# Where the keys and values of a cross-attention are made, and when the expert stage asks for its rows

## What was changed

Keys of all batches are made in period 0: in each step TensorE does one product of 128x512 into `cbank` (two steps make one of 32 groups), ScalarE copies every group to one of four stages, and SyncE stores it to `kT_dram`. `w_kv`'s key half (1 MB) is loaded at the start, to where `x_tok` lies later. Values are made in periods 1 and 2: in each step two products of 128x128 stand where `warm` stood, ScalarE copies them in the order shown, SyncE stores a half of a 128-row tile each four steps and loads the context for them. Period 3 keeps `warm`. In the cross-attention keys and values of a batch are loaded from DRAM (1 MB each) two batches ahead; the key and value products and their copies are gone, and the places of the query products change. In period 0 the step loops of TensorE, ScalarE and SyncE are written out. In the expert stage `m_xs` and the bias of block `i` are asked before the wait for block `i - 2`; the weights stay behind it, and the bias has a slot per block.

```
-        X_MID = {0: ("k", 0), 1: ("k", 2), 2: ("k", 3), 3: ("q", 0), 4: ("q", 2), 5: ("v", 0), 6: ("v", 2)}
-        X_LATE = {0: ("k", 1), 2: "xt", 3: ("q", 1), 4: ("q", 3), 5: ("v", 1), 6: ("v", 3)}
+        X_MID = {2: "xt", 4: ("q", 1), 5: ("q", 2), 6: ("q", 3)}
+        X_LATE = {3: ("q", 0)}
...
+            sp.dma_start(wk_front[:, :, :], dr["w_xkv"][:, :, 0:XI]).then_inc(in_wk, 16)
...
+            def value_half(c, i, h):
+                n = (NS // 2) * c + i
+                sp.wait_ge(v_copied, 8 * n + 4 * h + 5)
+                sp.dma_start(v_rows[bass.ds(n, 1), :, h * 512:(h + 1) * 512].rearrange("o p c -> (o p) c"), v_stage[:, h, :])\
+                  .then_inc(v_stored[h], 16)
+            def value_context(n, h):
+                sp.dma_start(v_ctx[:, h], ctx_t[:, bass.ds(n, 1)].rearrange("p o k c -> p (o k) c")).then_inc(v_in[h], 16)
...
+            for h in range(2):
+                value_context(0, h)
...
+                if s == 1:
+                    for j in range(4):
+                        sp.wait_ge(k_stored[j], 16 * 8)
+                    sp.dma_start(wv_front[:, :, :].rearrange("p (k c) d -> p k c d", k=KD),
+                                 dr["w_xkv"][:, :, XI:2 * XI].rearrange("p k (c d) -> p k c d", d=D)).then_inc(in_wv, 16)
...
-                    def load_rows(i):
+                    def load_rows(i, values=False):
                         for u in range(2):
                             sp.wait_ge(hc_ready, 4 * (NS * s + 2 * i + u) + 1)
                             sp.dma_start(bc[:, u], src[bass.ds(2 * i + u, 1)].broadcast_to([P, 2, CC]))\
                               .then_inc(bc_loaded[u], 16)
+                            if values:
+                                value_half(s - 1, i - 1, u)
+                                value_context((NS // 2) * (s - 1) + i, u)
                     load_rows(0)
                 if s >= 2:
                     move_x2(s - 2)
-                if s < NCH:
+                if s == 0:
+                    def store_keys(g):
+                        m, c = g // 4, g % 4
+                        sp.wait_ge(k_copied, g + 1)
+                        sp.dma_start(kT_dram[2 * c:2 * c + 2, :, m, :].rearrange("b p c -> p b c"),
+                                     k_stage[:, g % 4, :].rearrange("p (b c) -> p b c", b=2)).then_inc(k_stored[g % 4], 16)
+                    for i in range(1, NS // 2):
+                        load_rows(i)
+                        for g in range(4 * (i - 1), 4 * i):
+                            store_keys(g)
+                    for g in range(4 * (NS // 2 - 1), 4 * (NS // 2)):
+                        store_keys(g)
+                elif s <= 2:
+                    with sp.Fori(1, NS // 2) as i:
+                        load_rows(i, True)
+                    for h in range(2):
+                        value_half(s - 1, NS // 2 - 1, h)
+                        if s == 1:
+                            value_context(NS // 2, h)
+                elif s < NCH:
                     with sp.Fori(1, NS // 2) as i:
                         load_rows(i)
...
+            for h in range(2):
+                sp.wait_ge(v_stored[h], 16 * (NTILE + 1))
+            for j in range(2):
+                sp.dma_start(x_kT[:, j], kT_dram[j]).then_inc(x_k[j], 16)
+                sp.dma_start(x_v[:, j], v_dram[j].rearrange("h p c -> p h c")).then_inc(x_vs[j], 16)
...
+                nxt, other = b.near(1).index, 1 - b.slot
+                plan_x.wait_full(sp, ("s", NH - 1), b.near(-1))
+                sp.dma_start(x_kT[:, other], kT_dram[bass.ds(nxt, 1)].rearrange("o p m c -> (o p) m c")).then_inc(x_k[other], 16)
+                plan_x.wait_full(sp, ("o", NP // 2 - 1), b.near(-1))
+                sp.dma_start(x_v[:, other], v_dram[bass.ds(nxt, 1)].rearrange("o h p c -> (o p) h c")).then_inc(x_vs[other], 16)
...
+            expert, block_at = {}, {}
+            def load_weights(i):
+                sp.dma_start(w_1[:, KD * (i % 2):KD * (i % 2) + KD, :], dr["w_1"][:, bass.ds(expert[i] * KD, KD), :]).then_inc(m_w1[i % 2], 16)
             for i in range(NBLK):
+                expert[i] = sp.value_load(blk_tab[0:1, 0, i:i + 1], min_val=0, max_val=NE - 1)
+                block_at[i] = sp.value_load(blk_tab[0:1, 1, i:i + 1], min_val=0, max_val=NROWS // S - 1)
+                if i == 0:
+                    load_weights(0)
+                    sp.wait_ge(m_sent, 16 * NTILE)
+                sp.dma_start(w["xs"][:, i], blocks[bass.ds(block_at[i], 1)].rearrange("o p h d -> (o p) h d")).then_inc(m_x[i], 16)
+                sp.dma_start(w["b1"][:, i, :], dr["b_1"][bass.ds(expert[i], 1), :].rearrange("o (m p) -> p (o m)", p=P),
+                             allow_slow_non_contiguous=True).then_inc(m_b1[i % 3], 16)
                 if i >= 2:
                     sp.wait_ge(m_hid, 4 * (i - 1))
-                expert = sp.value_load(blk_tab[0:1, 0, i:i + 1], min_val=0, max_val=NE - 1)
-                block_at = sp.value_load(blk_tab[0:1, 1, i:i + 1], min_val=0, max_val=NROWS // S - 1)
-                sp.dma_start(w_1[:, KD * (i % 2):KD * (i % 2) + KD, :], dr["w_1"][:, bass.ds(expert * KD, KD), :]).then_inc(m_w1[i % 2], 16)
-                if i == 0:
-                    sp.wait_ge(m_sent, 16 * NTILE)
-                sp.dma_start(w["xs"][:, i], blocks[bass.ds(block_at, 1)].rearrange("o p h d -> (o p) h d")).then_inc(m_x[i], 16)
-                if i >= 3:
-                    sp.wait_ge(m_gel, 4 * (i - 2))
-                sp.dma_start(w["b1"][:, i % 3, :], dr["b_1"][bass.ds(expert, 1), :].rearrange("o (m p) -> p (o m)", p=P),
-                             allow_slow_non_contiguous=True).then_inc(m_b1[i % 3], 16)
+                if i >= 1:
+                    load_weights(i)
...
+                def values_out(i, u):
+                    if u % 4 == 0:
+                        act.wait_ge(v_stored[u // 4], 16 * ((NS // 2) * (s - 1) + i + 1))
+                    act.wait_ge(v_full, TC * (s - 1) + 8 * i + u + 1)
+                    act.activation(v_stage[:, u // 4, (u % 4) * P:(u % 4 + 1) * P], cbank[u % 2][:, P:2 * P], ACT.Copy)\
+                       .then_inc(v_copied, 1)
...
                         if s < NCH and not (last and u == 7):
                             decay_of(j + 1, u + 1)
+                        if s in (1, 2):
+                            if not first or u >= 2:
+                                values_out(i - (u < 2), (u - 2) % 8)
+                            if not first or u:
+                                save(j - 1, u - 1)
...
+                        if s in (0, 3):
+                            save(j, u)
+                        if s == 0 and u % 2 == 0 and j:
+                            keys_out(j // 2 - 1)
...
+                def keys_out(g):
+                    act.wait_ge(k_full, g + 1)
+                    if g >= 4:
+                        act.wait_ge(k_stored[g % 4], 16 * (g // 4))
+                    act.activation(k_stage[:, g % 4, :], cbank[g % 2][:, :], ACT.Copy).then_inc(k_copied, 1)
...
+                if s == 0:
+                    keys_out(TC // 2 - 1)
+                if s in (1, 2):
+                    save(TC - 1, 7)
+                    for u in (6, 7):
+                        values_out(NS // 2 - 1, u)
...
+                def stateless(j, u, first=False):
                     pe.wait_ge(st_copied, TC * (s - 1) + j + 1)
+                    if s in (1, 2) and not first:
+                        pe.wait_ge(v_copied, TC * (s - 1) + j)
...
+                def values(i, u):
+                    if s == 1 and u == 0:
+                        pe.wait_ge(in_wv, 16)
+                    if u % 4 == 0:
+                        pe.wait_ge(v_in[u // 4], 16 * ((NS // 2) * (s - 1) + i + 1))
+                    pe.wait_ge(st_copied, TC * (s - 1) + 8 * i + u + 3)
+                    for k in range(KD):
+                        c = (u % 2) * P
+                        ins = pe.matmul(cbank[u % 2][:, P:2 * P], v_ctx[:, u // 4, k, :], wv_front[:, 4 * k + u // 2, c:c + P],
+                                        start=k == 0, stop=k == 1)
+                    ins.then_inc(v_full, 1)
...
+                def keys(j):
+                    g, k = j // 2, j % 2
+                    m, c = g // 4, g % 4
+                    if j == 0:
+                        pe.wait_ge(in_ctx, 16)
+                        pe.wait_ge(in_wk, 16)
+                    if k == 0 and g >= 2:
+                        pe.wait_ge(k_copied, g - 1)
+                    ins = pe.matmul(cbank[g % 2][:, :], wk_front[:, k, m * P:(m + 1) * P], ctxT[:, k, c * 512:(c + 1) * 512],
+                                    start=k == 0, stop=k == 1)
+                    if k:
+                        ins.then_inc(k_full, 1)
...
+                        if s == 0:
+                            keys(j)
...
+                            if s in (1, 2):
+                                values(i, u)
+                            elif s < NCH:
```

(57 more changed lines are left out.)

82 lines of the change are left out of this document (38 added, 44 removed).

## The computation

```
x = LN(x + selective_scan_block(x))         # 512 channels x 16 states, position by position
x = LN(x + gated_recurrence(x, ctx, ctx))   # state = tanh(A(gate*state + (1-gate)*inp) + B inp)
x = LN(x + bit_ffn(x))                      # weights in {-1,0,1}, 8-bit activations
x = LN(x + causal_attention(x))             # 16 heads of 16
kv = ctx @ w_kv; k, v = split(kv)           # 16 heads of 64: k and v are 256 x 1024 a batch
x = LN(x + (softmax(q k / 8) v @ w_out + b) * tanh(gate))     # q from LN(x) @ w_q
x = LN(x + expert(x))                       # one of 4 experts by argmax, gelu, LN inside
```

## Where the time went without the edit

| | |
|---|---|
| median of 3 runs | 2166.85 us (2165.59 to 2167.57) |
| profiled execution | 2167.83 us, span 2165.9 us |
| busy in the span | TensorE 1742.5, VectorE 1501.1, ScalarE 943.6, GpSimd 362.2 us |
| periods 0, 1, 2, 3 (first to last scan) | from 45, 235, 442 and 650 us |
| period 4 | 848 to 941 us |
| cross-attention | 1410 to 1882 us |
| expert stage | from 1937 us |

### Its profile

The page is one execution under the profiler, slowest core; times in us unless marked ns, Lnnn a source line. Parts: engine busy times, 40 slices in busy tenths (PEclk is TensorE's granted clock), DMA queues, the critical chain, the costliest instruction groups (busy, mean ns, idle before and its releaser), DMA issues. The chain is left out here.

```text
span 2165.9 us, 42625 instructions
## 1 busy us (share of the span) xinstructions
PE 1742.5 (80%) x12948; PEld 1089.2 (50%) x12973; DVE 1501.1 (69%) x4130; ACT 943.6 (44%) x3076; POOL 362.2 (17%) x301
## 2 busy tenths in 40 slices
PE   6667888978878876856668988879999999747876
PEld 2113444444444444633346665546666666636665
DVE  5997999699879974358848787826666666513555
ACT  3443455345425531227746565525444455312220
POOL 0661355045405530000000000000000000020101
PEclk8889999999999996557869899989999999959998
DMA  5220121112112211019000000000000000032220
GB/s 179 68 68 22 50 58 49 42 49 58 40 32 49 58 30 69 0 64 233 5 0 2 1 0 0 1 6 6 6 6 5 5 5 0 1 88 83 84 85 8
DMA packets 54940, 87.35 MB, mean 40 GB/s; under 512 B 16127, under 2 KB 32896, under 8 KB 52161
## 3 DMA queue, kind: packets, MB, share of 16 engines
q1 hardware_dynamic: 53024, 82.02, 13.8%
q0 software_dynamic: 1824, 4.21, 0.6%
HBM read 70.44 MB, written 14.46 MB: 39 GB/s over the span
## 5 line engine op out<-in xcount | busy, mean ns | idle before, releaser
L1703 POOL TENSOR_TENSOR scan_out<-scan_out,bc 128x512 f32<-128x512 f32 x256 | 324.2, 1267 | 469.1 <-DVE gs L1165 377.5
L1826 PE MATMUL ybank<-scan_out,ident 128*128 128x512 f32 x512 | 307.7, 686 | 106.8 <-POOL scan_out L1703 106.2
L1205 DVE TENSOR_TENSOR_SCAN scan_out<-gbank,dbx 128x512 f32<-128x512 f32 x256 | 313.2, 1223 | 12.9 <-ACT gbank L697 1.8
L1800 PE MATMUL cbank<-gs,a_part 128*128 128x8 f16 x5120 | 175.0, 167 | 30.5 <-DVE gs L1197 22.6
L1826 PEld LDWEIGHTS ybank<-scan_out,ident 128*128 128x128 f32 x512 | 80.7, 197 | 226.5 <-POOL scan_out L1703 226.4
L697 ACT ACTIVATE gbank<-ee,a_coef 128x504 f32<-128x504 f32 x256 | 174.8, 683 | 6.9 <-issue 6.8
L1169 DVE TENSOR_TENSOR dbx<-um,bc 128x504 f32<-128x504 f32 x256 | 175.9, 687 | 0.1
L1722 POOL DMA_INDIRECT xs_dram<-x_row,pos_u x16 | 15.7, 980 | 950.9 <-DVEq L1640 946.3
L1800 PEld LDWEIGHTS cbank<-gs,a_part 128*128 128x128 bf16 x5120 | 153.4, 98 | 38.7 <-DVE gs L1197 32.9
L712 ACT ACTIVATE s_cur<-cbank 128x16 f32<-128x16 f32 x256 | 47.1, 184 | 243.3 <-PE cbank L1800 243.3
L1793 PEld LDWEIGHTS cbank<-pparts,identb 128*128 128x128 bf16 x768 | 61.1, 103 | 140.3 <-issue 127.4
(11 more groups left out here) (288 smaller groups left out, 3538.6 us busy)
## 6 DMA issues: line engine op xcount, KB each, us to landing
bc<-bcd SPq DMA_DIRECT2D x64, 512.0 KB, 4.8
w<-in_w SPq DMA_DIRECT2D x11, 1024.0 KB, 5.0
xs_dram<-no_row SPq DMA_DIRECT2D x1, 8995.0 KB, 61.4
m_xs<-xs_dram SPq DMA_DIRECT2D x11, 257.0 KB, 5.2
xTc<-in_xT SPq DMA_DIRECT2D x4, 512.0 KB, 4.6
ctxT<-in_ctxT SPq DMA_DIRECT2D x1, 2048.0 KB, 13.7
xtk<-in_x_tok SPq DMA_DIRECT2D x4, 512.0 KB, 9.6
x_row<-x2c SPq DMA_DIRECT2D x32, 64.0 KB, 2.1
```

Of the source, the lines that this page charges most:

```text
L1205: dve.tensor_tensor_scan(hh[:, u % 2].rearrange("p b t -> p (b t)"), gbank[u % 2][:, :], dbx[:, u % 2].rearrange("p b t -> p (b t)"), 0.0, ...
L1703: pool.tensor_tensor(hc[:, u % 2, :], hh[:, u % 2].rearrange("p b t -> p (b t)"), bc[:, u // 4, 1, :], ALU.mult).then_inc(hc_ready, 1)
L1800: ins = pe.matmul(cbank[u % 2][:, m * B:(m + 1) * B], a_parts[a][:, k, m * P:(m + 1) * P], gs2[:, g, k * B:(k + 1) * B], start=False, stop ...
L1826: pe.matmul(ybank[u % 4][:, :], ident[:, :], hc[:, u % 2, :], start=False, stop=True, skip_group_check=True).then_inc(hc_used, 1)
```

## A guess before measuring

Bounds: VectorE in period 0's scans, TensorE in the cross-attention loop; in the expert stage TensorE waited 61.3 us for rows. Sum: 2167.8 - 66.5 - 17 - 43 + 10 + 12 + 2 = 2065.3, said as 2065 us; range 2033 to 2100.

## Timing with the edit

Change in run time: -3.7%.

The changed kernel took 2087.49 us (median of 4 runs, 2079.56 to 2088.36); the kernel before, run beside it, took 2166.22 (2165.15 to 2167.57). The ratio is 0.9628, 95% interval 0.9604 to 0.9652. I had said 2065 with a range from 2033 to 2100: the range holds the result, the value is 22 us too low. The profiled execution is the shortest of the four, 2079.56 us (span 2077.8); the last experiment looks at what sets it apart.

The account below looks back on a forecast made before the run.

Parts of the forecast that it names:

- Cross-attention loop: Cross-attention: a batch falls from 55.4 to 45.9 us with 5.2 us idle; gain 66.5 us, ends 97 and 36.
- (b): Cross-attention loop becomes bound by softmax: idle 9.6 us a batch, 31 us less gain, 2096 us; chance 0.13.
- (c): Cross-attention loop stays dense on TensorE, 0.8 us idle a batch: 2035 us; chance 0.10.
- Its start: Start of cross-attention: the first scores can start earlier, part of the queries at half clock; gain 17 us, ends 21 and 13.6.
- Last stage: Expert stage: nine waits for rows and clock dips go, block 14.4 us; gain 43 us, ends 33 and 47.
- Key stores: Period 0: ScalarE waits 1.8 us for a store, VectorE is held 1.4 us, seven times: 10 us lost.
- Values in periods 1 and 2: Steps of periods 1 and 2: the value copy adds 0.19 us in two steps, 12 us lost, ends 0 and 32.
- Rival (a): Front costs more: steps of 2.45 us from TensorE's load-bound values, key stores at 13 us; 2088 us; chance 0.20.
- Ends of the periods: Ends of three periods: a last copy and product before the next inputs, 0.6 to 0.8 us each, 2 us lost.
- Rival (e): Cross-attention loop: granted clock falls to 1.2 GHz, slower; whole gain gone at mean clock 0.74, 2350 us at 0.5; chance 0.02.
- What would show it: Signs across stages; wrong if steps exceed 2.4 us, no stall follows the stores, or the loop's clock is under 0.95.

Follow-up runs that it names:

- the last experiment: The changed kernel run once more, unedited, for a second profile: 2088.73 us (2081.85 to 2090.72), the profiled execution 2088.3 us.
- the first experiment: The changed kernel with only ScalarE's order in periods 1 and 2 changed, the value copy behind the two tanh: 2059.84 us, 0.9494 of the kernel before.

## Review

### Why the prediction was right in size and 22 us off

The range held, but the mechanism forecast for periods 1 and 2 did not, and that the value is only 22 us off is in part luck: in the profiled execution the front cost 27 us more than forecast, and the later stages and a term that I didn't have gave 13 of them back.

**Cross-attention loop: right.** The batch was to be 45.9 us and is 45.0 (46.6 with a dip); the gain is 71.2 us for 66.5 forecast. The middle between the ends of idle time, 5.2 us, came out as 4.8, at the place I had named, beside VectorE's norms (TensorE's waits at 1704.99 and 1709.59 stand beside them). The place was reasoned; the middle itself was no sum, and that it came so close is luck. Rivals (b), 9.6 us idle, and (c), 0.8, are out.

**Its start: right.** 17.6 us for 17, with the half clock in it.

**Last stage: sum right, one term named wrongly.** 41.8 us in the blocks and most of another 4.1 ahead of the first, for 43 forecast; block 14.25 for 14.4. But the wait of 3.6 us, which I put wholly to the landing of the rows, was 1.1 us of register reads queued on SyncE behind its wait and 2.5 us of landing. The change moved both; a kernel that moves only one gains only that.

**Key stores: right, the start too small.** The first of the four stores above lands 5.3 us after its issue (5.2 forecast; the median of all is 5.5), ScalarE waits 13.0/7 = 1.86 us (1.8), VectorE 1.51 (1.4), seven times. The trace gives 13.8 us for the period, not 10: the rest is the first key product at half clock, 1.5 us, and a few tenths in each stall. I had called the start-up free; together with the shift of 1.1 us ahead of the first scan it costs 2.6.
The page "DMA: Bandwidth & Descriptors" of the Trainium skill, section on the anatomy of one DMA, had made me weigh 13 us, by a late receipt from HBM. No such delay beyond the one forecast made the difference: the store landed 5.3 us after its issue, the load of that size in 5.2.

**Values in periods 1 and 2: the step that failed.** I forecast +0.095 us a step, 12 us; it was +0.25, 31.7 us, the outer end of my range of 0 to 32. I had seen the copy between decay and state copy, and the cell's product waiting for it. But I priced the detour on the chain as it was, a ring of two steps through scan and contraction, and took only what the copy added to it. The new wait closes a second, shorter ring: cell product, tanh, decay, value copy, cell product, all within one step, and with the decay of 0.68 us inside, which was off the path before. Summed from the rows of the step shown above (products 0.93, the two tanh 0.32, decay and entry copy 0.72, value copy 0.26, hand-over 0.25) it is 2.48 us. The prediction never made this sum. The end of the range had the right size from a wrong reason, TensorE's load; the first experiment gave 2.2 us a step with that load unchanged. Rival (a) forecast 2088 by that load: its time came out and its cause did not.

**Ends of the periods.** 4.0 us between periods for 2 forecast. I give no account of the other 2.

**Front given back.** 51.3 us lost by the end of period 3 are 46.6 by the end of causal attention, and in the other executions the clock takes some 8 more on the way. I had a term for neither. The account of the miss, for the profiled run: values +19.7, key stores and start +4.9, the rest of the front +2.7; loop -4.7, its start -0.6, last stage -2.9, given back -4.7; together +14.4, which is 2079.6 against 2065.3. The other 8 us up to the median are, by the one longer execution that was profiled, the clock between 842 and 1496.

**Rival (e)**, half clock in the loop, did not come: 0.98. By the page "TensorE: Matmul & The Clock Gate" of the Trainium skill, Part 4 on transposes, it would have come. The row of 1535 to 1840 speaks against it here: with eight of a batch's twelve projections gone, TensorE was busy 271 of 305 us and was granted 0.98.

**What would show it.** I had written that steps over 2.4 us in periods 1 and 2 would prove me wrong. They are 2.49 on average.

### What to carry to other kernels

Before an instruction is put into an in-order queue and another engine is made to wait for it, walk every ring that the new wait closes, not only the ring that bounded the kernel before: list what stands ahead of it in its queue since the last point where the waiting engine gave something. Here the same copy cost 31.7 us behind the decay and some 2 us behind the tanh; the same stores cost 12 us with all four behind the second row load of a trip and none of it with three ahead of it. And where an engine that bounds a loop has waits of 1 to 2 us at fixed places, move work of that length there; three moved pieces of 1.84 us a batch brought some 25 us in the loop.

### What I had not expected of the hardware

Two reads of a register from SBUF on SyncE between two transfers put 1.66 us between their issues where it is 0.54 without (the issues at 1935.70 and 1937.36 in the changed kernel, 1980.92 and 1981.46 in the one with rows late):

```profile
1935.70 0.34 SPq L690 DMA_DIRECT2D w<-in_w  x1
1937.36 0.37 SPq L698 DMA_DIRECT2D m_xs<-xs_dram  x1
```

```profile
1980.92 0.35 SPq L695 DMA_DIRECT2D w<-in_w  x1
1981.46 0.37 SPq L690 DMA_DIRECT2D m_xs<-xs_dram  x1
```

That is 1.1 us for the pair, and in the last stage of the kernel before, where it stood behind a wait, it was all on the path (3.6 against 2.5 us). Second, less work was slower: half of the value products left out raised the time by 14 us, with the clock at 0.86 and 0.92 in two periods where it was 1.00. Third, waits cost more than their length. For the same eight blocks TensorE was busy 126.8 us with waits of 3.6 us, 117.2 with waits of 2.5, and 114.0 with none (clock 0.92, 0.99 and 1.00).
